# ViT tower on 8 cores: biases and class turn before the third transfer, one class output product added by VectorE, gates' rests with 64 rows

### What does this kernel compute?

```python
h = patches(x) @ W_proj.T + b_proj                    # 64 tokens an image, 768 -> 192
h = concat([cls_tok, h], axis=1)                      # 65 tokens
# attention: 12 heads of 64, causal, so the class token sees only itself
xn = layernorm(h)
q, k, v = (einsum('bqd,hdm->bqhm', xn, W) + b for W, b in ((W_Q, b_Q), (W_K, b_K), (W_V, b_V)))
p = softmax(where(causal, q @ k.T / 8, -1e5))
h = h + einsum('bqhm,hmd->bqd', p @ v, W_O) + b_O
# 8 routed experts (2 of 8 per token, limited to 2 of 4 groups) and one shared, 192 -> 128 -> 192
xn = layernorm(h)
s = sigmoid(xn @ gate_weight.T)                       # gate_bias is added for the choice alone
h = h + sum_e cw[:, e] * (silu(xn @ w1[e].T) * (xn @ w3[e].T)) @ w2[e].T + shared(xn)
```

### What was edited?

In the embedding, both tiles' bias products run right after the first transfer, and the turn of the class row after the second, with four warm products before the third; the warm products around the turn of tile 0 are gone. VectorE copies the turned class columns ahead of tile 0's statistics. The class output is one product, into bank 3; VectorE adds it to `h0` of both tiles, and the projections start their banks afresh. The gates' first parts come ahead of their rests, which now use 64 rows and stand right before the hidden rests; the gate of tile 1 is finished after `hidden_a(1)`, not before it.

```diff
             def embed(t, chunks):
...
-                    mm = pe.matmul(bank(t)[:, 0:D], x, pix0[:, c, 0:D], start=(c == 0), stop=(c == KC - 1))
+                    mm = pe.matmul(bank(t)[:, 0:D], x, pix0[:, c, 0:D], start=(t == 0 and c == 0),
+                                   stop=(c == KC - 1))
...
-                pe.matmul(bank(t)[:, 0:D], ones[:], brow[:], start=False, stop=False)
+                pe.matmul(bank(t)[:, 0:D], ones[:], brow[:], start=(t == 1), stop=False)
...
                 if t == 0:
                     pe.wait_ge(d_o, 16)
+                else:
+                    pe.wait_ge(cout_kept, NT)
                 for j in range(HP):
-                    mm = pe.matmul(bank(2 + t)[:, 0:D], z[:, j, t, :], wo[:, j, :], start=False, stop=(j == HP - 1))
+                    mm = pe.matmul(bank(2 + t)[:, 0:D], z[:, j, t, :], wo[:, j, :], start=(j == 0), stop=(j == HP - 1))
...
-            def class_output_of(t):
-
-                if t == 0:
-                    pe.wait_ge(osum_done, 1)
-                    pe.wait_ge(s_shifted, 4)
-                pe.matmul(bank(2 + t)[:, 0:D], ones[:], osum[:, 0, :], start=True, stop=False)
-
             def class_output():
-                pe.wait_ge(z_act, 1)
+
                 pe.wait_ge(osum_done, 1)
-                pe.matmul(bank(4)[0:32, 0:D], ones[:, 0:32], osum[:, 0, :], start=True, stop=True).then_inc(cout_done, 1)
-
-            def gate(g):
+                pe.wait_ge(s_shifted, 4)
+                pe.matmul(bank(3)[:, 0:D], ones[:], osum[:, 0, :], start=True, stop=True).then_inc(cout_done, 1)
+
+            def gate_a(g):
                 if g == 2:
                     pe.wait_ge(cxb_done, 1)
-                c = tile_columns(g)
-                a, d = (x2_a[:, c], x2_d[:, c]) if g < 2 else (cxb[:, 0, :], cxb[:, 1, :])
-                dst = bank(2)[:, g * NR:(g + 1) * NR]
-                pe.matmul(dst, a, gate_w[:, 0, :], start=True, stop=False)
-                mm = pe.matmul(dst, d, gate_w[:, 1, :], start=False, stop=True)
+                a = x2_a[:, tile_columns(g)] if g < 2 else cxb[:, 0, :]
+                pe.matmul(bank(2)[:, g * NR:(g + 1) * NR], a, gate_w[:, 0, :], start=(g == 0), stop=False,
+                          skip_group_check=True)
+
+            def gate_d(g):
+                d = x2_d[0:DR, tile_columns(g)] if g < 2 else cxb[0:DR, 1, :]
+                mm = pe.matmul(bank(2)[:, g * NR:(g + 1) * NR], d, gate_w[0:DR, 1, :], start=False, stop=True,
+                               skip_group_check=True)
                 if g == 1:
                     mm.then_inc(gate_done, 1)
...
             keep_warm(9, bank(5))
-            for n in range(3):
-                pe.wait_ge(d_pix0[n], 16)
-                embed(0, (2 * n,))
-                if n == 2:
-                    embed_bias(0)
-                embed(0, (2 * n + 1,))
-                if n < 2:
-                    keep_warm(1, bank(5))
+            pe.wait_ge(d_pix0[0], 16)
+            embed(0, (0, 1))
+            for t in range(NT):
+                embed_bias(t)
+            pe.wait_ge(d_pix0[1], 16)
+            embed(0, (2, 3))
             pe.wait_ge(c_step, 5)
             pe.wait_ge(consts, 1)
...
             mm.then_inc(c_turned, 1)
+            keep_warm(4, bank(5))
+            pe.wait_ge(d_pix0[2], 16)
+            embed(0, (4, 5))
             pe.wait_ge(d_pix1[0], 16)
-            embed(1, (0,))
-            embed_bias(1)
-            embed(1, (1, 2))
+            embed(1, (0, 1, 2))
             pe.wait_ge(d_pix1[1], 16)
             embed(1, (3, 4, 5))
-            keep_warm(2, bank(5))
             turn_tile(0, xn1, xn1_done, 2, x1_turned)
-            keep_warm(2, bank(5))
...
             values_d(1)
+            class_output()
             turn_p(2)
             turn_p(3)
-            class_output()
-            class_output_of(0)
             project(0)
             attend(1)
-            class_output_of(1)
             project(1)
...
             hidden_a(0)
+            gate_a(0)
+            gate_a(2)
+            turn_tile(1, xn2, xn2_done, 4, x2_turned)
             pe.wait_ge(x2_dve, 1)
-            gate(0)
-            gate(2)
-            turn_tile(1, xn2, xn2_done, 4, x2_turned)
+            gate_d(0)
+            gate_d(2)
             hidden_d(0)
             pe.wait_ge(x2_act, 2)
+            gate_a(1)
+            hidden_a(1)
             pe.wait_ge(x2_dve, 2)
-            gate(1)
-            hidden_a(1)
+            gate_d(1)
             hidden_d(1)
...
                 dve.wait_ge(cout_done, 1)
-                nc.vector.tensor_tensor(c_h1[:], bank(4)[0:IMG, 0:D], c_row[:], ALU.add).then_inc(c_step, 1)
+                nc.vector.tensor_tensor(c_h1[:], bank(3)[0:IMG, 0:D], c_row[:], ALU.add).then_inc(c_step, 1)
+                for t in range(NT):
+                    nc.vector.tensor_tensor(h0[:, t, :], bank(3)[:, 0:D], h0[:, t, :], ALU.add
+                                            ).then_inc(cout_kept, 1)
...
                 dve.wait_ge(wo_done, t + 1)
+                dve.wait_ge(cout_kept, t + 1)
...
-            dve.wait_ge(tok_done, 1)
-            deviation(0, bank(0)[:, 0:D], mv1, stats1, ln1, 0)
             dve.wait_ge(c_turned, 1)
...
+            dve.wait_ge(tok_done, 1)
+            deviation(0, bank(0)[:, 0:D], mv1, stats1, ln1, 0)
```

More of the change, by code:

```diff
@@ L145, in vit_tower @@
             "qk_done", "q_kept", "k_kept", "v_done", "v_kept"))
-        cv_done, cv_kept, osum_done, cout_done = (sem(n) for n in ("cv_done", "cv_kept", "osum_done", "cout_done"))
+        cv_done, cv_kept, osum_done, cout_done, cout_kept = (sem(n) for n in (
+            "cv_done", "cv_kept", "osum_done", "cout_done", "cout_kept"))
         s_done, s_max, s_shifted, s_exp, s_sum, p_done, p_turned, pt_kept = (sem(n) for n in (
```

### What did one profiled run look like?

How to read it: one execution, slowest core, us unless ns; L and a number is a source line. 1 busy time by engine, 2 the same in 40 slices (tenths; PEclk the granted TensorE clock), 3 DMA queues, 4 the chain that set the end, 5 groups by cost and what they waited for, 6 DMA issues and landing times.

```text
span 66.8 us, 1499 instructions; the slowest of 8 cores (65.1 to 66.8 us)
## 1 busy us (share of the span) xinstructions
PE 61.4 (92%) x589; PEld 47.9 (72%) x589; DVE 32.4 (49%) x102; ACT 23.4 (35%) x63; POOL 22.7 (34%) x53
## 2 busy tenths in 40 slices
PE   5996579999999999999999898999999999999950
PEld 2344269788979898565678696989886777979930
DVE  0034005681236668599635845515985603992040
ACT  0891001123877296847480201017702306100000
POOL 5427003070000999930003030600000299889000
PEclk9999999999999999999999999999999999999999
DMA  0598998999999730000000000000000000000101
GB/s 0 154 307 182 243 296 273 330 301 334 337 340 335 278 128 26 0 5 5 10 0 0 0 0 0 0 0 10 0 0 0 0 0 0 0 5 0 59 2 59
DMA packets 2187, 6.71 MB, mean 101 GB/s; under 512 B 250, under 2 KB 772, under 8 KB 2180
## 3 DMA queue, kind: packets, MB, share of 16 engines
q1 hardware_dynamic: 2168, 6.61, 32.3%
q10 hardware_dynamic: 12, 0.00, 0.1%
HBM read 6.42 MB, written 0.20 MB: 99 GB/s over the span
## 4 chain that ended last, share of the span: by engine, by line
PE 82%; DMA 10%; DVE 1%; SPq 1%; issue 1%; ACT 0%
PE pair L494 13%; DMA pix<-first 10%; PE pair L527 10%; PE pair L504 7%; PE pair L455 6%; PE pair L351 5%; PE pair L334 5%; PE pair L305 5%; PE pair L362 4%; PE pair L342 4%; PE pair L317 4%; PE pair L443 3%; PE pair L369 3%; PE pair L417 2%; PE pair L516 2%; PE pair L299 1%
## 5 line engine op out<-in xcount | busy, mean ns | idle before, releaser
L494 PE MATMUL pair<-x_a,wffn 128*128 128x257 f32 (+2 forms) x48 | 8.9, 336 | 0.3 <-ACT x_a L722 0.3
L494 PEld LDWEIGHTS pair<-x_a,wffn 128*128 128x128 f32 x48 | 7.2, 191 | 1.4 <-ACT x_a L722 0.4
L305 PE MATMUL pair<-pix 128*128 128x192 f32 x24 | 5.6, 356 | 1.6 <-DMA pix<-first 1.6
L299 PE MATMUL pair<-const-bfloat16-1.0 128*128 128x512 bf16 x15 | 5.9, 527 | 0.8 <-PEq L1003 0.8
L527 PE MATMUL pair<-w,hid 128*128 128x192 f32 x36 | 6.6, 332 | 0.0
L305 PEld LDWEIGHTS pair<-pix 128*128 128x128 f32 x24 | 4.2, 204 | 3.1 <-DMA pix<-first 3.1
L527 PEld LDWEIGHTS pair<-w,hid 128*128 128x128 f32 x36 | 5.8, 189 | 0.5 <-DVE hid L876 0.3
L219 POOL TENSOR_TENSOR mv<-mv,power 128x1 f32<-128x1 f32 x4 | 2.2, 550 | 11.5 <-DVE mv L762 11.5
L865 DVE TENSOR_TENSOR hid<-pair,silu 128x257 f32<-128x257 f32 (+2 forms) x8 | 3.6, 455 | 4.1 <-ACT silu L681 4.0
L681 ACT ACTIVATE silu<-pair 128x257 f32<-128x257 f32 (+2 forms) x8 | 3.2, 409 | 6.5 <-PE pair L504 6.4
L647 ACT ACTIVATE q<-pair,wqk 128x128 f32<-128x128 f32 x12 | 3.5, 365 | 4.9 <-PE pair L353 4.9
(11 more groups left out here) (152 smaller groups left out, 117.4 us busy)
## 6 DMA issues: line engine op xcount, KB each, us to landing
wffn<-w_ffn SPq DMA_DIRECT2D x3, 576.0 KB, 11.3
wqk<-w_qk SPq DMA_DIRECT2D x2, 588.0 KB, 8.6
pix<-first SPq DMA_DIRECT2D x3, 320.0 KB, 5.3
w<-w SPq DMA_DIRECT2D x1, 864.0 KB, 13.6
wv<-w_v SPq DMA_DIRECT2D x1, 576.0 KB, 7.6
wo<-w_o SPq DMA_DIRECT2D x1, 576.0 KB, 8.8
pix<-second SPq DMA_DIRECT2D x2, 192.0 KB, 7.8
out<-y_out SPq DMA_DIRECT2D x2, 96.0 KB
```

Source lines behind the costliest of these rows:

```text
L299: pe.matmul(dst[:, 0:columns], warm, nc.const_aps.tensor(1.0, [P, columns], BF16), start=True, stop=True)
L305: mm = pe.matmul(bank(t)[:, 0:D], x, pix0[:, c, 0:D], start=(c == 0), stop=(c == KC - 1))
L494: pe.matmul(bank(b + m)[:, i * width:(i + 1) * width], wffn[:, g, w:w + P], x2_a[:, x0:x0 + width], start=(i == 0), stop=False, skip_group ...
```

### How long did it take before?

| | before |
|---|---|
| median of 3 | 69.79 us (69.72 to 69.79) |
| profiled execution's own time | 69.69 us |
| its span, slowest core | 66.8 us (cores: 65.1 to 66.8) |
| PE busy | 61.4 us, 92% of the span |
| DVE, ACT, POOL busy | 32.4, 23.4, 22.7 us |
| chain that ended last | PE 82%, DMA 10%, DVE 1% |
| granted TensorE clock | 0.999 to 1.000 on every core |

### Faster or slower?

Run time went down by 2.9%.

The kernel with the change took 67.54 us (median of 4, 67.30 to 68.07) against 69.75 us (median of 4, 69.14 to 69.79), a ratio of 0.971 with a 95% interval of 0.963 to 0.979.

The account below looks back on a forecast made before the run. TensorE was taken to bound the kernel where the change acts, its chain leaving it only for short copies. Embedding 0.67 plus attention output 0.5, gates zero, made 1.17 us: 69.79 to about 68.6 us, range 68.1 to 69.3 us.

Parts of the forecast that it names:

- the forecast of 1.17 us: Whole kernel: 0.67 us from the embedding plus 0.5 us from the attention output, the gates' stage set at zero.
- going from the chain to the time: Whole kernel: the 1.17 us gained was taken from the measured 69.79 us, giving about 68.6 us.
- Embedding, forecast 0.67 us: Embedding: 0.87 us of TensorE work falls into transfer gaps; last three chunks end at about 11.95 us instead of 12.62.
- The warm products that went, forecast to give nothing: Embedding: the removed warm products filled a wait for statistics and a copy, which stays, so they give nothing.
- Class output, forecast 0.5 us: Attention output: one 0.33 us class product remains of 0.96 us, 0.63 us less for TensorE; about 0.5 us gained.
- the late `z` copy: Attention output: VectorE's `z` copy stands behind two additions of about 0.35 us, so the second projection starts 0.15 us late.
- Gates, forecast zero: Gates: rests may save 0.1 us, but exponential, silu table and routing come some 1.5 us later; set at zero.
- this path: Gates: late exponential, silu table and routing; first product of hidden halves ends within 0.1 us of its bank being wanted.
- a saving of up to 0.1 us by the 64-row rests: Gates: the rests may save 0.1 us by standing beside the hidden rests.

### Why was the prediction wrong?

**The direction was right.** Of the 2.2 us first measured, the change itself is worth about 1.0 us. The main cause of that gain is that TensorE's chain lost products in two places: 0.87 us of bias products and class turn behind the third pixel transfer, and class output products ahead of the first projection. With the embedding part alone the time was 67.54 us against 68.69 us (ratio 0.983) and with the class output part alone 67.76 us (0.984). In the profiles the whole change shortens the slowest core by 0.82 us before the first query product and by 0.61 us up to the second projection, and gives back 0.43 us in the feed-forward stage: 1.00 us. That the forecast of 1.17 us came near it is in part luck: embedding and class output were put 0.15 and 0.11 us too low, and the gates' loss of 0.43 us, put at zero, went the other way.

**The first step that failed: going from the chain to the time.** The prediction took 1.17 us of chain from 69.79 us and ended at 68.6 us, so it left the time outside the chain as it was. The chain lost 1.00 us, so this would still have been near 68.8 us, yet the time was 67.54 us. The rest, 1.2 us, is mostly no saving of the chain: the profiled execution before had 2.9 us outside its longest span, and after it was 1.9 us. In 15 later executions of the same kernel before, this part was 1.7 to 2.0 us and the longest span 66.1 to 67.7 us, median 66.7 us; in 8 executions of the whole change it was 1.8 to 2.1 us and the span 65.5 to 66.0 us, median 65.7 us. So the spans differ by 1.0 us again, and the whole change measured anew was 67.67 us against 68.69 us (ratio 0.982, 0.974 to 0.989). About one microsecond of the 2.2 us first measured belongs to the executions before it and not to the change. That part can move by itself: with only idle-time warm products put back, the spans stayed and it rose to 2.0 to 2.9 us. Its cause was not found. The range reached 0.5 us below the forecast, and this was more.

**Embedding, forecast 0.67 us: right mechanism, wrong size.** The step was that the bias products and the turn would fall into gaps between transfers, and that the last pixel transfer would then hold the chain. The size rested on one core in which that transfer landed at 10.9 us. In the kernel before, the first query product comes 5.04 us after the third pixel transfer is seen (SyncE then issues its next transfer), on all eight cores, however early the last one lands. In the profile after that distance was 4.13 us on the core with the latest third transfer, a gain of 0.91 us, the 0.87 us of removed products and little else. The last transfer, seen at 10.55 us, did not hold that core: its chain runs over tile 0's normalisation, behind which VectorE came to tile 1's statistics at 11.86 us. Over the eight cores the distance was 4.13 to 6.15 us, as other limits take over. Where the third transfer is early and the start is slow the gain vanishes: on a core that saw it at 6.6 us the first query product still came at 12.75 us, and in the kernel before at 12.64 us on the core with the slowest first passes. There TensorE itself is the limit. In that core's chain the first nine warm products took 4.00 us, 0.44 us each, and the first four passes over pixels 1.60 us, 0.40 us each, against 0.16 us for later ones; then the biases and four more warm products (0.98 us, 0.25 us each) filled the time. So the change draws the slowest core in, more than it helps the others: the longest span fell by 1.0 us, the mean over all cores by 0.7 us (65.93 to 65.27 us, over the 15 and 8 executions above, with all three parts of the change). The durations of those first products are those of the 1.2 GHz level and the later ones of 2.4 GHz, although the column of the granted clock reads 1.00 in both stretches. The Trainium skill (TensorE: Matmul & The Clock Gate, What's actually happening) gives these two levels, the lower for an array that was idle, and the durations agree.

**The warm products that went, forecast to give nothing: right.** Put back into the new kernel, they left the first query product where it was against the landings (12.74 us with the last transfer at 9.98 us, 12.70 us with 9.94 us), 1.08 and 1.06 us behind the last pixel product.

**Class output, forecast 0.5 us: undersized.** The step was 0.63 us less for TensorE, less 0.15 us for a second `z` copy that VectorE's two new additions hold up. It gave 0.61 us, and 0.63 us alone. TensorE's saving was sized well, but the late `z` copy did not happen: the two additions took 0.60 us together and made the stretch from the class row's addition to the end of its norm 2.77 us where it had been 2.36 us, and VectorE had room for that. Before, it stood idle for 0.13 us ahead of its copy of `z`; now it did so for 0.07 us, and the copy started 0.03 us after the second tile's attention products ended.

**Gates, forecast zero: a loss of 0.43 us.** The stage from the first hidden product to the last addition took 23.43 us in place of 23.00 us, with the gates' part alone too. Two things did it. The gates became complete after the second group's first parts, so the exponential, the silu table (1.28 us), the routing and the first product of hidden halves came late, and the third hidden group waited 0.32 us for its bank; completing tile 1's gate ahead of those products took the wait away. The prediction saw this path but had it end within 0.1 us of need, and it counted on a saving of up to 0.1 us by the 64-row rests that was no saving: gates and first two groups took 0.11 us more, and 0.30 us more when that gate was put ahead. In the chains a step of 64-row products takes 0.10 to 0.11 us, and a pass of 128 rows and 8 columns took no more (0.22 us for two), so only a partner in the other rows pays. And the switch costs: the first 64-row step behind 128-row products takes 0.30 us, and with tile 1's gate put ahead its rest took 0.31 us and the first parts behind it 1.54 us in place of 1.44 us. The Trainium skill (TensorE: Matmul & The Clock Gate, Why this matters for your kernels) states that one product with few rows takes the time of a full one and that the gain lies in running several at once; the trace agrees. It also says (TensorEngine Tiling (Array Packing), Key Properties) that a change of tiling mode drains TensorE; the longer first product agrees with that.

### What carries over to other kernels?

Take work out from behind the transfer that lands last on the slowest core, and price it there over all cores: a gain read from one core is cut short by the next limit, and the fixed stretches behind it (equal within 0.02 us on eight cores here) can be read from any one. Before moving a small product behind a large one, follow what waits for it around the engines to the bank that comes free at the end: the gates' exponential came 1.65 us later after the first hidden product (5.77 us in place of 4.12 us) and cost 0.32 us of TensorE, and the rest stayed hidden. Compare time less longest span of both kernels before crediting a change with a time that the chains do not show.

### What was not expected of the hardware?

The time outside the longest span is not fixed for a kernel: 2.9 us in its profiled execution and 1.7 to 2.0 us in 15 later ones for the kernel before, with 3.3 us once more in another, and 2.0 to 2.9 us for one that differs from the whole change in four idle-time products. And landings vary between cores: the third pixel transfer was seen at 6.6 to 8.8 us on the cores of one execution, which sets the span one for one where the chain starts at it; in the kernel before the first query product came 5.04 us behind it on all eight cores.
